# Rank counts ahead of slot sums, shifted equality, one-hot ranks on GpSimd and weight tables in the selection stage

## The diff under test

- In each turn PE makes the column counts (place) ahead of the slot sums (slots).
- A matmul with 1024 times the identity adds 1024 to the rank count wherever there is an edge. The removed edges are then found by two equality tests of a whole quad, without a product with the adjacency.
- The one-hot matrix of the ranks, made by ACT in two passes (Square, Relu), becomes an ACT copy and an equality test on GpSimd.
- ACT copies the moved matrix ahead of the cast of the third part.
- The weight tables are made in the selection stage, on DVE after the first marks; the pad table is made on GpSimd after its products with the adjacency.

```diff
@@ stage_front, GpSimd
+                    step(G.tensor_scalar(marker, identf[:], MARK, None, ALU.mult))
...
+                    step(G.memset(nothing, 0.0))
+                    step(G.tensor_scalar(PADS, slot_no[:], number, BIG, ALU.is_ge, ALU.mult))
+                    step.wait()
+                    step(G.tensor_scalar(PADS[:, 1:SLOTS:2], PADS[:, 1:SLOTS:2], -1.0, None, ALU.mult))
                     pool.wait_ge(mask_in, 16)
                     G.tensor_copy(mrow[0:B, :], mrow8[0:B, :]).then_inc(mask_row, 1)
+                    def ranks_one_hot(q):
+                        pool.wait_ge(off_ranked, q + 1)
+                        G.tensor_scalar(PT[:, quad(q), :], off_rank[q % 2], number, None, ALU.is_equal).then_inc(PT_ready, 1)
+
                     for q in range(QUADS):
                         without_hi(q)
                         without_mid(q)
+                        ranks_one_hot(q)
@@ stage_front, PE
+                        nc.tensor.matmul(rank[:], marker, nat[:, quad(q), :], start=True, stop=True)
                         for g in range(QG):
-                            mm = nc.tensor.matmul(rank[:, g, :], natT[:, q * QG + g, :], upper[:], start=True, stop=True)
+                            mm = nc.tensor.matmul(rank[:, g, :], natT[:, q * QG + g, :], upper[:], start=False, stop=True,
+                                                  skip_group_check=True)
...
-                        if q >= 2:
-                            rank_degrees(q - 2)
+                        if q >= 3:
+                            rank_degrees(q - 3)
...
                     for t in range(QUADS + 2):
+                        if t < QUADS:
+                            place(t)
+                        else:
+                            pe.wait_ge(P_ready, QUADS)
+                            rank_degrees(t - 3)
                         if t >= 2:
                             slots(t - 2)
-                        if t < QUADS:
-                            place(t)
                         if t + 1 < QUADS:
                             rank_and_key(t + 1)
@@ stage_front, ACT
-                        nc.scalar.activation(off_rank[q % 2], rb[:], ACT.Square, bias=minus_number).then_inc(off_ranked, 1)
-                        act.wait_ge(off_ranked, q + 1)
-                        nc.scalar.activation(PT[:, quad(q), :], off_rank[q % 2], ACT.Relu, bias=one, scale=-1.0).then_inc(PT_ready, 1)
+                        nc.scalar.copy(off_rank[q % 2], rb[:]).then_inc(off_ranked, 1)
...
+                        if 0 < t <= QUADS:
+                            keep_moved(t - 1)
                         if t < QUADS:
                             lo(t)
-                        if 0 < t <= QUADS:
-                            keep_moved(t - 1)
@@ stage_front, DVE
                     node_sums(1)
-                    step = Steps(dve, tables)
...
-                    step(V.tensor_copy(WEIGHTS, hats))
                     node_sums(2)
...
-                    cstep(V.tensor_scalar(large, cond, -1000.0, 1000.0, ALU.mult, ALU.add))
+                    cstep(V.tensor_scalar(large, cond, -1000.0, 1000.0 + MARK, ALU.mult, ALU.add))
...
-                    cstep(V.tensor_scalar(twice, divisor, 2.0, None, ALU.mult))
+                    cstep(V.tensor_scalar(twice, divisor, 2.0, -MARK, ALU.mult, ALU.add))
...
-                        dve.wait_ge(nat_ready, q + 1)
...
-                            for g in range(QG):
-                                n = q * QG + g
-                                ins = V.scalar_tensor_tensor(out=removed[q % 2][:, g, :], in0=rank[:, g, :], scalar=at_count[:, n:n + 1],
-                                                             in1=nat[:, n, :], op0=ALU.is_equal, op1=ALU.mult)
+                            ins = V.tensor_tensor(removed[q % 2], rank[:], at_count[:, quad(q)].unsqueeze(2).broadcast_to(bc), ALU.is_equal)
@@ stage_selection, PE and DVE
+                        if n == 0:
+                            pe.wait_ge(weights_made, 1)
...
+                    def make_weights():
...
+                        V.tensor_copy(WEIGHTS, hats).then_inc(weights_made, 1)
+
                     for r in range(turns[0].slots):
                         mark(0, r)
+                    make_weights()
```

More of the change, by code:

```diff
@@ L338, in stage_front @@
         def stage_front():
-            A_RING, XQ = 6, 16
+            A_RING, XQ, MARK = 6, 16, 1024.0
             CHUNKS = B // XQ
-            number, back, minus_number, one, eps = [take([N, 1]) for _ in range(5)]
+            back, minus_number, one, eps = [take([N, 1]) for _ in range(4)]
             order, last, times = take([N, N]), take([N, N], BF16), take([N, N], BF16)
-            mrow8, mrow = take([N, N // 4]), take([N, N])
+            mrow8, mrow, marker = take([N, N // 4]), take([N, N]), take([N, N], BF16)
             mrow8 = mrow8.bitcast(U8)
@@ L353, in stage_front @@
             nb, half, cond, up, skip, large, divisor, twice, key = [take([N, B]) for _ in range(9)]
-            at, dist, size, hats = take([N, 1]), take([N, ORDERS]), take([N, ORDERS]), take([N, ORDERS])
-            evens, half_count, middle = take([N, SLOTS]), take([N, 1]), take([N, 1])
             total, mean, var, root, rstd = [take([N, B]) for _ in range(5)]
@@ L558, in slots @@
                         nc.tensor.matmul(cs[:], onesb[:], keep[q % 2], start=True, stop=True).then_inc(summed, 1)
-                    pe.wait_ge(made, 14)
+                    pe.wait_ge(made, 15)
                     for q in range(QUADS + 2):
@@ L585, in _ @@
                             move(t - 1)
-                    pe.wait_ge(P_ready, QUADS)
-                    rank_degrees(QUADS - 2)
                     rank_degrees(QUADS - 1)
@@ L649, in _ @@
                     act.wait_ge(tables, 1)
-                    act.wait_ge(made, 14)
+                    act.wait_ge(made, 15)
                     for q in range(QUADS + 1):
@@ L699, in _ @@
                     node_sums(0)
-                    dve.wait_ge(made, 14)
+                    dve.wait_ge(made, 15)
                     V.tensor_scalar(last, identb[:], back, None, ALU.mult).then_inc(last_ready, 1)
                     node_sums(1)
-                    step = Steps(dve, tables)
[L704 to L729, removed]
-                    step(V.tensor_copy(WEIGHTS, hats))
                     node_sums(2)
@@ L814, in stage_selection @@
             cells_room, hot_room, om_room = take([N, RAW + WORK]), take([N, 2 * HOT], BF16), take([N, 2 * OM], BF16)
+            evens, half_count, middle, at = take([N, SLOTS]), take([N, 1]), take([N, 1]), take([N, 1])
+            dist, size, hats = [take([N, ORDERS]) for _ in range(3)]
+            weighing, weights_made = sem("se_weighing"), sem("se_weights_made")
             hot_ready, sorting, first_read, spread, kept, weighted, summed, agg_copied = [sem("se_" + n) for n in (
@@ L1042, in sort_turn, with do @@
                             nc.vector.tensor_tensor(row, row, t.om[:, m, :], ALU.mult).then_inc(weighted, 1)
+                    def make_weights():
+                        V = nc.vector
+                        step = Steps(dve, weighing)
+                        def do(ins):
+                            step(ins)
+                            step.wait()
+                        do(V.tensor_scalar(evens, slot_no[:], 2.0, number, ALU.mult, ALU.is_le))
+                        do(V.tensor_reduce(half_count, evens, AX, ALU.add))
+                        do(V.tensor_scalar(middle, half_count, -1.0, MIDDLE + 1.0, ALU.mult, ALU.add))
+                        for n, (tau, w) in enumerate(TAUS):
+                            do(V.tensor_scalar(at, number, tau, -tau, ALU.mult, ALU.add))
+                            do(V.tensor_tensor(at, at, middle, ALU.add))
+                            do(V.tensor_scalar(dist, slot_no[:, 0:ORDERS], at, None, ALU.subtract))
+                            do(V.scalar_tensor_tensor(out=size, in0=dist, scalar=-1.0, in1=dist, op0=ALU.mult, op1=ALU.max))
+                            do(V.tensor_scalar(dist, size, -w, w, ALU.mult, ALU.add))
+                            if n == 0:
+                                do(V.tensor_scalar(hats, dist, 0.0, None, ALU.max))
+                            else:
+                                do(V.scalar_tensor_tensor(out=hats, in0=dist, scalar=0.0, in1=hats, op0=ALU.max, op1=ALU.add))
+                        V.tensor_copy(WEIGHTS, hats).then_inc(weights_made, 1)
                     for r in range(turns[0].slots):
                         mark(0, r)
+                    make_weights()
                     for n in range(len(turns)):
@@ L1121, in stage_first @@
         def stage_first():
-            nonlocal PT, COUNT1, AGG, WEIGHTS, PADS, nothing
+            nonlocal PT, COUNT1, AGG, WEIGHTS, PADS, nothing, number
             used[0] = 0
@@ L1128, in stage_first @@
             PADS, nothing = take([N, SLOTS], BF16), take([N, 2], BF16)[:, 0:1]
```

(3 more changed lines are left out.)

## The program it belongs to

```python
h = jnp.maximum(_layernorm(x, axis=-1), 0.0)        # goes into the first layer as x
neigh = (adj_ > 0) & ~eye
ni = neigh.astype(jnp.int32)
rank = jnp.cumsum(ni, axis=-1) - ni
nb = ni.sum(-1)
skip = jnp.maximum(jnp.where(nb > T, (nb + K - 1) // K, 1), 1)     # T, K = 10, 2
rem = neigh & (sk > 1) & (rank % sk == sk - 1) & mask[:, :, None]  # sk = skip[:, :, None]
rem = rem | jnp.swapaxes(rem, 1, 2)
adj_d = jnp.where(rem, 0.0, adj_)
nd = adj_d > 0
s = jnp.sort(jnp.where(nd[..., None], x[:, None, :, :], jnp.inf), axis=2)
nv = nd.sum(2)
...
for tau, w in zip(TAUS, WTS):                       # quantiles 0.25, 0.5, 0.75
    pos = tau * jnp.maximum(nv - 1, 0)
    ...
    agg = agg + w * (v_lo + frac * (v_hi - v_lo))
```

## The kernel as it stood

| what | value |
|---|---|
| time, median of 3 runs | 1420.98 us (1419.49 to 1421.87) |
| the profiled execution: its time, its span | 1422.15 us, 1420.3 us |
| busy: PE, DVE, ACT, GpSimd | 913.0, 1116.4, 439.0, 335.4 us |
| mean granted TensorE clock | 0.807 of full speed |
| DMA engines' mean busy share, first fortieth of the span | 8 tenths, 180 GB/s |

### Its profile

The page is one execution under the profiler, slowest core; times in us unless marked ns, Lnnn a source line. Parts: engine busy times, 40 slices in busy tenths (PEclk is TensorE's granted clock), DMA queues, the critical chain, the costliest instruction groups (busy, mean ns, idle before and its releaser), DMA issues. The chain is left out here.

```text
span 1420.3 us, 30643 instructions
## 1 busy us (share of the span) xinstructions
PE 913.0 (64%) x12671; PEld 686.6 (48%) x12671; DVE 1116.4 (79%) x1797; ACT 439.0 (31%) x850; POOL 335.4 (24%) x386
## 2 busy tenths in 40 slices
PE   4565577765866508830888200748878876993998
PEld 3443355432545307510677200435555554992998
DVE  7777499899999992377688798749999998785444
ACT  4577332322212201331788521320000000551332
POOL 7222000000000003124576552360000001884111
PEclk8799688986768755675899655779999998996999
DMA  8000000000000000000000000000000000000001
GB/s 180 2 1 1 2 2 2 3 2 1 2 2 3 2 0 0 0 1 2 1 1 1 0 0 2 10 0 3 2 3 2 3 3 2 1 2 13 12 20 31
DMA packets 28998, 11.30 MB, mean 8 GB/s; under 512 B 19648, under 2 KB 28864, under 8 KB 28864
## 3 DMA queue, kind: packets, MB, share of 16 engines
q1 hardware_dynamic: 28864, 9.39, 3.0%
HBM read 7.28 MB, written 2.10 MB: 7 GB/s over the span
## 5 line engine op out<-in xcount | busy, mean ns | idle before, releaser
L1028 DVE TENSOR_TENSOR room<-room 128x512 f32<-128x512 f32 (+4 forms) x213 | 162.5, 767 | 24.5 <-ACT room L975 11.6
L1030 DVE TENSOR_TENSOR room<-room 128x512 f32<-128x512 f32 (+4 forms) x210 | 161.4, 770 | 0.7
L2125 PEld LDWEIGHTS x_gat<-PARTS,room 128*128 128x128 bf16 x3840 | 132.5, 99 | 19.6 <-issue 0.8
L2125 PE MATMUL x_gat<-PARTS,room 128*128 128x64 bf16 x3840 | 139.9, 194 | 0.0
L975 ACT COPY room<-se_gat 128x320 f32<-128x320 f32 (+5 forms) x124 | 57.9, 473 | 179.2 <-PE se_gat L928 154.9
L928 PE MATMUL se_gat<-room,PARTS 128*64 128x80 bf16 (+5 forms) x2880 | 103.0, 225 | 1.0 <-issue 1.0
L1069 POOL COPY room<-room 128x256 f32 x16 | 6.4, 402 | 398.7 <-PEq L175 398.7
L952 PE MATMUL se_agg<-room,identf 128*128 128x512 f32 (+2 forms) x144 | 54.1, 530 | 67.4 <-DVE room L1042 67.3
L2122 PE MATMUL x_gat<-room 128*128 128x512 bf16 x160 | 62.2, 389 | 54.6 <-DVE room L2170 34.1
L914 PE MATMUL se_gat<-room,onesb 128*128 128x320 bf16 (+5 forms) x124 | 46.7, 377 | 65.8 <-DVE room L1008 62.6
L2161 DVE TENSOR_TENSOR room<-room,x_gat 128x1024 f32<-128x1024 f32 x72 | 87.0, 1209 | 0.6 <-PE x_gat L2125 0.6
(11 more groups left out here) (395 smaller groups left out, 2438.6 us busy)
## 6 DMA issues: line engine op xcount, KB each, us to landing
room<-in_adj_dram SPq DMA_DIRECT2D x16, 256.0 KB, 4.7
X<-in_x_dram SPq DMA_DIRECT2D x4, 512.0 KB, 6.1
out_dram<-X SPq DMA_DIRECT2D x16, 128.0 KB, 2.0
room<-in_L_gnn_W_post_dram SPq DMA_DIRECT2D x2, 96.0 KB, 2.2
room<-in_L_gnn_b_dram SPq DMA_DIRECT2D x3, 64.0 KB, 2.9
room<-in_L_gnn_W_dram SPq DMA_DIRECT2D x2, 64.0 KB, 2.0
w<-in_L_gnn_W_dram SPq DMA_DIRECT2D x3, 32.0 KB, 2.1
room<-in_L_gnn_att_W_dram SPq DMA_DIRECT2D x1, 64.0 KB, 2.4
```

The lines of the kernel that those rows point to most:

```text
L1028: step(nc.vector.tensor_tensor(t.rows(low), t.rows(one), t.rows(other), ALU.min))
L1030: step(nc.vector.tensor_tensor(t.rows(high), t.rows(one), t.rows(other), ALU.max))
L2125: mm = nc.tensor.matmul(piece[:, g, :], marks[:, g * N:(g + 1) * N], PARTS[:, part, s * SG + g, :], start=False, stop=True, skip_group_che ...
```

## Timing with the edit

The kernel now needs 2.6% less time.

| | before | after |
|---|---|---|
| time, median of 4 runs | 1421.42 us (1419.49 to 1422.80) | 1388.72 us (1384.39 to 1391.80) |
| the profiled execution: its span | 1420.3 us | 1385.2 us |
| the loop starts (first key comparison on DVE) | 49.21 us | 42.72 us |
| the front ends (end of its last ACT pass) | 150.84 us | 107.36 us |
| from there to the end of the span | 1269.5 us | 1277.8 us |

The ratio is 0.9743, with a 95% interval of 0.9694 to 0.9793: 32.7 us faster, inside the range. The front gave more than that: it ends 43.5 us earlier, 6.5 us of them ahead of the loop and 37.0 us in the loop and its tail. Behind the front the profiled execution took 8.4 us longer, so that the two profiled executions differ by 35.1 us.

A forecast was written before the change was run, and what follows sets the result against it. The prediction took a ring of PE and ACT to bound the front's loop; 23 us over 14 full turns, 1 us in the outer ones and 6 us ahead of the loop sum to 30 us: 1391 us, range 1382 to 1403.

The forecast's parts named there:

- A ring of PE and ACT, no full engine: Front loop: each 5.96 us turn is set by PE and ACT waiting on each other; DVE works 4.55, waits 1.41.
- 0.5 us of waiting stays, 4.3 us a turn: Front loop after the change: PE, ACT, DVE near 3.5 to 4 us, turn 1.66 us less, 23 us over 14 turns.
- DVE's floor: Front loop: DVE's work per turn after the change, 3.78 us, with two whole-quad passes priced at 0.69 us each.
- Neither addition fills a turn: Front loop: the added 512-column PE matmul and GpSimd pass, the latter at most 1.15 us, do not set the turn.
- 6 us ahead of the loop, as the loads still bound the stretch: Before the loop: moving the tables recovers an estimated 6 us of ACT's 10.11 us behind DVE's variance.
- The tables cost nothing in the selection: Selection: the moved tables fall into DVE's 11.57 us wait for the first gather and add no time.
- The sum of 30 us: Whole kernel: total gain forecast from the loop and the stretch ahead of it, giving 1391 us.

## Afterwards

### Why the prediction came true, and where it was off

The main cause is the order of two queues. Before, PE made the slot sums ahead of the column counts, the slot sums waited for ACT's copy of the moved matrix, and ACT began the turn's work only with the counts: a ring that took 5.96 us, of which DVE waited 1.41 us. With only the two queue orders changed, the turn fell to 4.46 us and the front by 23.8 of the 43.5 us that the whole change took from it; with only the orders put back in the changed kernel the turn rose from 3.59 to 5.08 us and the front by 22.4 us. Once the ring was gone DVE's work set the turn, and the shorter searches and ACT's saved pass brought it from 4.46 to 3.59 us; ahead of the loop, the moved tables let it start 6.5 us earlier.

The ring had one more member, which the prediction left out. ACT cast the third part ahead of the copy, and that cast waited for GpSimd's subtraction. ACT in the kernel before, at the head of the turn and at that cast:

```profile
134.20 0.69 ACT L612 ACTIVATE room<-fr_rb,room 128x512 f32<-128x512 f32 x1 [1.12 <-PE fr_rb L529]
...
138.15 0.41 ACT L647 CAST PARTS<-room 128x256 bf16<-128x256 f32 x1 [0.48 <-POOL room L466]
```

So ACT's new order took this wait of 0.48 us and the cast out of the ring. How much of the gain is ACT's order and how much PE's was not tried.

- *A ring of PE and ACT, no full engine*: right, but for GpSimd's part in it. Shorter searches alone left the turn at 5.95 us, DVE waiting 2.28 us in place of 1.41; the time didn't fall (ratio 1.0028, 0.9996 to 1.0060).
- *0.5 us of waiting stays, 4.3 us a turn*: this is the term that was mis-sized. The turn is 3.59 us and DVE has no wait in it. Of the error of 0.71 us, 0.52 are that waiting. The other 0.19 are DVE's floor: its 3.78 us priced the two new passes at a length of 0.69 us each, but passes that follow each other start 0.60 us apart though each is 0.68 us long, so six passes take 3.59 us. The loop and its tail gave 37.0 us, not 24: some 10 us of the difference are this term over 14 turns, and some 3 us came in the outer turns.
- *Neither addition fills a turn*: right, though GpSimd's comparison takes 1.56 us, not at most 1.15. GpSimd still waits 0.77 us a turn. Put back on ACT, the two passes make the turn 4.23 us, with ACT busy throughout, and the front 8.1 us longer: with the ring gone, ACT stands next behind DVE.
- *6 us ahead of the loop, as the loads still bound the stretch*: right, 6.5 us, though ACT's wait for DVE's variance fell by 9.6 us, from 10.11 to 0.50: DVE now waits 4.01 us there for a load of the nodes. With the tables put back the loop starts 6.8 us later.
- *The tables cost nothing in the selection*: right. They fit in the wait for the first gather, which shrank from 11.57 to 7.86 us. From the first marks to the first sort it took 15.23 us with them and 14.35 before, but PE's own matmuls account for the difference: the same 268 kept it busy 13.39 us at a granted clock of 0.79 and 12.50 us at 0.84. With only the orders changed, and no tables there, the stretch took 15.56 us at 0.77.
- *The sum of 30 us*: the time fell by 32.7 us, but as the result of two errors that offset each other, and that is luck. The front gave 43.5 us, and the profiled execution lost 8.4 us behind it, 5.4 of them in the selection, which the prediction hadn't thought of. Unchanged code there takes longer or shorter from one execution to the next: one turn of the selection took 36.38 us at a granted clock of 0.81 in the kernel before and 42.66 us at 0.60 with only the searches changed. Across the eight kernels traced, the stretch behind the front took 1269.5 to 1282.1 us, the kernel before at its low end, and single runs of the kernel before alone took 1418 us at a mean clock of 0.809 and 1435 us at 0.797. So the time of unchanged code swings with the granted clock. Why the profiled changed kernel drew 8.4 us more, and whether the denser front has a share in that, stays open; it wasn't tried.

The parts don't add: undone one at a time they lengthen the front by 22.4 (orders), 13.0 (searches), 8.1 (one-hot ranks) and 6.3 us (tables), 49.8 us in all against 43.5 us for the whole. DVE's shorter searches, outside the ring, were worth next to nothing while it stood (2.0 us of front for the searches alone) and their full 0.87 us a turn once it was gone. ACT's saved pass, inside the ring, counted even with the old orders: the turn was 5.08 us with it and 5.96 us before.

### What to carry to other kernels

In a pipelined loop where no engine is full, look for the instruction that heads a queue while it waits for another engine, and for what stands behind it ready to go. Moving that ahead can be worth more than shortening an operation: here two changed orders took 1.50 us off a turn of 5.96 us, and searches shorter by 0.87 us took off 0.01. Then price the floor of the engine that is left by distances from start to start, not by lengths. And where most of the kernel lies behind the change and its pace moves with the granted clock, read the gain from the changed stretch in the trace, for the whole time carries swings of several microseconds that aren't the change's.

### What was not expected of the hardware

- Small DVE operations were slowed tenfold beside GpSimd: in the kernel before, a 128x12 operation with two SBUF inputs took 1.82 us while GpSimd centred the nodes, and 0.17 us a few steps later and in the changed kernel's selection, with GpSimd idle. The Trainium skill, GPSIMD Engine Reference, "Key points", says that GpSimd shares its SBUF interfaces with VectorE and contends with DVE instructions that are in a 2-port perf mode or have two SBUF inputs; the trace agrees for the two inputs. One-input steps of 128x12 were slowed as well, 1.01 us for 0.17; whether they were in such a mode no run here shows. In the loop, where each DVE pass reads PSUM, its length stayed at 0.68 us beside GpSimd.
- GpSimd's comparison of a 128x512 f32 tile with one value per partition took 1.56 us, longer than its product with the adjacency of that shape (1.20 us). The Trainium skill, GPSIMD Engine Reference, "Engine selection", in its row on elementwise add, multiply and maximum, calls one-input operations roughly line-rate and two-input ones about twice as slow as DVE's; here the one-input comparison was the slower one, at 2.3 times the 0.68 us of DVE's passes of that shape.
- PE held a granted clock of 1.00 over the whole of the changed loop's full turns, where it had had 0.90 before. The new order alone doesn't explain it: with both orders put back in the changed kernel, and PE waiting 1.08 us for ACT's copy in each turn, the clock was 1.00 as well (52 to 120 us); with only the orders changed it was 0.97 (56 to 118 us).
